# Wide attention layers in double slots of two head pairs, with the O product beside the scores

**Profile.** The page is one execution under the profiler, slowest core; times in us unless marked ns, Lnnn a source line. Parts: engine busy times, 40 slices in busy tenths (PEclk is TensorE's granted clock), DMA queues, the critical chain, the costliest instruction groups (busy, mean ns, idle before and its releaser), DMA issues. The chain is left out here.

```text
span 2109.8 us, 50608 instructions
## 1 busy us (share of the span) xinstructions
PE 1983.6 (94%) x18664; PEld 1642.0 (78%) x18664; DVE 1414.2 (67%) x2898; ACT 1276.3 (60%) x3249; POOL 562.3 (27%) x676
## 2 busy tenths in 40 slices
PE   7999996978999999999999999999999998899997
PEld 6777775977888888888777787877878876777786
DVE  4777875544545545555577887888788874677775
ACT  3777775545555555555556665666566653677775
POOL 3323320000000000000035755766666651000000
PEclk8999998999999999999999999999999998899999
DMA  5434442021000000000001000000000001344442
GB/s 165 154 125 139 145 131 101 7 73 38 16 8 9 15 9 8 15 9 8 16 1 51 10 15 11 9 10 17 9 10 10 9 1 34 108 131 131 124 124 70
DMA packets 72858, 109.63 MB, mean 52 GB/s; under 512 B 7052, under 2 KB 62508, under 8 KB 72620
## 3 DMA queue, kind: packets, MB, share of 16 engines
q1 hardware_dynamic: 72332, 105.88, 16.5%
q10 hardware_dynamic: 288, 0.51, 0.1%
HBM read 69.18 MB, written 37.19 MB: 50 GB/s over the span
## 5 line engine op out<-in xcount | busy, mean ns | idle before, releaser
L1516 ACT ACTIVATE wide_P<-PS,MX 100x361 f32<-100x361 f32 x512 | 288.3, 563 | 407.3 <-DVE MX L1634 407.3
L1634 DVE TENSOR_REDUCE MX<-PS 100x2 f32<-100x722 f32 x256 | 231.7, 905 | 148.0 <-PE PS L1386 146.5
L615 ACT ACTIVATE L_P<-PS,MX 100x361 f32<-100x361 f32 x512 | 252.7, 565 | 122.0 <-DVE MX L745 122.0
L745 DVE TENSOR_REDUCE MX<-PS 100x2 f32<-100x722 f32 x256 | 219.6, 899 | 45.2 <-PE PS L501 44.9
L1815 POOL TENSOR_TENSOR wide_AC<-wide_T,wide_COSM 128x362 f32<-128x362 f32 x128 | 130.1, 1016 | 336.3 <-ACT wide_T L1465 334.1
L513 PE MATMUL PP<-CON,L_P 100*128 100x100 f32 x1536 | 184.1, 257 | 26.4 <-DVE L_PT L752 17.5
L513 PEld LDWEIGHTS PP<-CON,L_P 100*128 100x128 f32 x1536 | 151.2, 144 | 48.4 <-ACT L_P L615 33.7
L1395 PE MATMUL PP<-CON,wide_P 100*128 100x100 f32 x1536 | 176.5, 251 | 0.0
L1395 PEld LDWEIGHTS PP<-CON,wide_P 100*128 100x128 f32 x1536 | 161.1, 142 | 9.0 <-issue 2.3
L1409 PE MATMUL PS<-wide_PT,wide_V 128*64 128x100 f32 (+1 forms) x3072 | 161.9, 254 | 0.0
L1409 PEld LDWEIGHTS PS<-wide_PT,wide_V 128*64 128x64 f32 (+1 forms) x3072 | 136.8, 137 | 31.0 <-issue 23.3
(11 more groups left out here) (242 smaller groups left out, 5355.2 us busy)
## 6 DMA issues: line engine op xcount, KB each, us to landing
strips<-L_KS SPq DMA_DIRECT2D x256, 90.5 KB
L_KA<-strips SPq DMA_DIRECT2D x64, 362.0 KB, 3.1
C<-ctx_t SPq DMA_DIRECT2D x32, 361.0 KB, 3.1
kept<-L_CTH SPq DMA_DIRECT2D x16, 361.0 KB, 4.7
kept<-L_CTL SPq DMA_DIRECT2D x16, 361.0 KB, 5.5
L_CTH<-kept SPq DMA_DIRECT2D x16, 361.0 KB, 4.2
L_CTL<-kept SPq DMA_DIRECT2D x16, 361.0 KB, 5.0
C<-in_ctx SPq DMA_DIRECT2D x8, 256.0 KB, 3.4
```

The costliest lines, as they stand in the source:

```text
L615: nc.scalar.activation(P[:, (4 * g + j) % 8, 0:SK], PSB[0:SQ, j, 0:SK], ACT.Exp, bias=MX[:, s % 2, 4 * q + j:4 * q + j + 1], scale=1.0).th ...
L745: nc.vector.tensor_reduce(MX[:, s % 2, 4 * q + 2 * i:4 * q + 2 * i + 2], PSB[0:SQ, 2 * i:2 * i + 2, 0:SK], AX.X, ALU.max, negate=True).the ...
L1516: nc.scalar.activation(P[:, (2 * g + i) % 4, 0:SK], PS_[i][0:SQ, 0:SK], ACT.Exp, bias=MX[:, s % 2, h:h + 1], scale=1.0, accum_out=DEN[:, s ...
L1634: nc.vector.tensor_reduce(MX[:, s % 2, 2 * p:2 * p + 2], PSB[0:SQ, 0:2, 0:SK], AX.X, ALU.max, negate=True).then_inc(Z["maxed"], 1)
```

**Old kernel.**

| what | value |
|---|---|
| time, median of 3 | 2117.78 us (2115.46 to 2123.31) |
| the profiled execution's own time | 2111.77 us |
| its span | 2109.8 us |
| granted TensorE clock, mean | 0.974 |
| TensorE matmuls busy | 1983.6 us (94%) |
| VectorE busy | 1414.2 us (67%) |
| ScalarE busy | 1276.3 us (60%) |
| GpSimd busy | 562.3 us (27%) |
| first score maximum of the wide stage | 481.4 us |
| last one | 1770.3 us |

**Reference program.**

```python
# L1, wide and plain                          # L2, wide and rotary
normed = x * rsqrt(mean(x**2) + EPS) * norm_w
q = split_heads(normed @ wq)                  # q = rope(x @ Wq) / sqrt(64)
k = split_heads(ctx @ wk)                     # k = rope(ctx @ Wk)
v = split_heads(ctx @ wv)
scores = einsum('bhqd,bhkd->bhqk', q, k)      # scores = where(mask, scores, -1e9)
attn = softmax(scores)
out = einsum('bhqk,bhkd->bqhd', attn, v)
x = x + out @ wo                              # then layer_norm(x)
```

**Change tried.** A slot becomes a double slot `d` of two pairs (4 in each step). TensorE computes the scores of both pairs, each in a set of banks of its own; then the O products (`weigh`) of the two pairs of the double slot before; then two K tiles; then it turns the first pair, does the `mid` products (V, R, O), turns the second pair and does the `late` ones (Q, X). The turned weights go back into the banks of the pair's own scores. The banks of `PP` become `PO` and the third of `BANKS`. Q tiles are spread so that every double slot has one, in odd and in even steps (four more places in `QH` and `QL`). `PT` has 4 places for 6. The context's split into high and low parts stands in double slot 1 for both halves, and on the two engines ahead of that slot's `mid` products, among which the O projection is. VectorE does both maxima first, then joins, K tiles, unloads; ScalarE all four exponentials first. A few buffers are merged to make room (`MF` into `MNEG`, `Y` into `XN`). The chunks of the L2 weights are split at other places.

```diff
-            BANKS = [*PJ, PSB[:, 3, :]]
-            PO = PSB[:, 2, :]
+            BANKS = [*PJ, PP[1]]
+            PO = PP[0]
...
-            QH, QL = local("QH", [128, 8, 2 * SQ], f32r), local("QL", [128, 8, 2 * SQ], f32r)
+            QH, QL = local("QH", [128, 12, 2 * SQ], f32r), local("QL", [128, 12, 2 * SQ], f32r)
...
+            def jobs_at(s, d):
+                first, mid, late = [], [], []
                 if s + 1 < NS:
-                    after_scores.append(("K", s + 1, p))
+                    first += [("K", s + 1, 2 * d), ("K", s + 1, 2 * d + 1)]
+                if s % 2 == 0 and s + 2 < NS:
+                    late.append(("Q", s + 2, 4 + d))
                 if s % 2 and s + 1 < NS:
-                    after_turn.append(("Q", s + 1, p))
...
+                    late.append(("Q", s + 1, d))
+                if s % 2 and d == 3 and s + 3 < NS:
+                    late.append(("X", s + 3, 0))
+                if d == 0 and s > 0:
+                    mid.append(("R", s - 1, 1))
+                if d == 0 and 0 < s < NS:
+                    mid.append(("V", s, 2))
+                if d == 1 and s > 0:
+                    mid.append(("O", s - 1, 0))
+                if d == 2 and s < NS:
+                    mid.append(("R", s, 0))
+                if d < 3 and s < NS:
+                    mid.append(("V", s, 3 + d))
+                if d >= 2 and s + 1 < NS:
+                    mid.append(("V", s + 1, d - 2))
+                return first, mid, late
...
+            def score_bank(g, i):
+                return PSB[:, 2 * (g % 2) + i, :]
...  TensorE, scores:
-                        if g:
-                            pe.wait_ge(Z["exped"], 2 * g)
+                        if g >= 2:
+                            pe.wait_ge(Z["unloaded_even"], g - 1)
+                            pe.wait_ge(Z["unloaded_odd"], g - 1)
...  TensorE, the order:
-                        if s < NS:
-                            scores(s, p)
-                        for key in after_scores:
+                        if s < NS:
+                            scores(s, 2 * d)
+                            scores(s, 2 * d + 1)
+                        if 1 <= G <= 4 * NS:
+                            weigh(2 * G - 2)
+                            weigh(2 * G - 1)
+                        for key in first:
                             job(key)
-                        if 1 <= g <= HP * NS:
-                            turn(g - 1)
-                        for key in after_turn:
+                        if s < NS:
+                            turn(2 * G)
+                        for key in mid:
                             job(key)
-                        if g % 2 and 3 <= g <= HP * NS + 1:
-                            weigh(g - 3)
-                            weigh(g - 2)
+                        if s < NS:
+                            turn(2 * G + 1)
+                        for key in late:
+                            job(key)
...  ScalarE, the order:
+                            for n in range(4):
+                                exponential(2 * G + n // 2, n % 2)
+                        for key in turns_of(G - 1):
+                            rotated_high(key)
+                        for key in first:
                             job(key)
+                        if s < NS:
+                            unload(2 * G)
+                        if d == 1 and s + 2 < NS:
+                            for k in range(KE):
+                                context_high(s + 2, k)
+                        for key in mid:
                             job(key)
+                        if s < NS:
+                            unload(2 * G + 1)
+                        for key in late:
+                            job(key)
...  VectorE, the order:
+                            maximum(2 * G)
+                            maximum(2 * G + 1)
+                        for key in turns_of(G - 1):
+                            join(key)
...
+                        for key in first:
+                            job(key)
+                        if s < NS:
+                            unload(2 * G)
+                        for key in turns_of(G - 1):
+                            rotated_low(key)
+                        if d == 1 and s + 2 < NS:
+                            for k in range(KE):
+                                context_low(s + 2, k)
+                        for key in mid:
+                            job(key)
+                        if s < NS:
+                            unload(2 * G + 1)
+                        if d == 0 and s:
                             scale(s - 1, 1)
+                        if d == 2 and s < NS:
                             scale(s, 0)
+                        for key in late:
                             job(key)
```

More of the change, by code:

```diff
@@ L1197, in jobs_at @@
[L1197 to L1207, removed]
@@ new lines, in jobs_at @@
+                if d == 1 and s > 0:
[7 more added lines that the diff above has]
+                return first, mid, late
+            SLOTS = [(s, d) for s in range(NS) for d in range(4)] + [(NS, 0), (NS, 1)]
+            FIRST = [("X", 0, 0)] + [("K", 0, p) for p in range(HP)] + [("Q", 0, p) for p in (4, 5, 6, 7, 0, 1, 2, 3)] + [("X", 2, 0)] + [("V", 0, c) for c in range(3)]
@@ L1216, in wide_layers, with q_slot, q_no, turns_of @@
             CHUNKS = [(0, "K", 0, 512), (0, "K", 512, 1024), (0, "Q", 0, 1024), (0, "V", 0, 512), (0, "V", 512, 1024),
-                      (1, "Q", 0, 1024), (1, "K", 0, 256), (1, "K", 256, 512), (1, "V", 0, 512), (1, "K", 512, 768), (1, "K", 768, 1024),
+                      (1, "Q", 512, 1024), (1, "Q", 0, 512), (1, "K", 0, 256), (1, "K", 256, 512), (1, "V", 0, 512), (1, "K", 512, 768), (1, "K", 768, 1024),
                       (1, "V", 512, 1024)]
[L1219 to L1225, removed]
+            CHUNKS_AT = {(13, 0): [5], (14, 0): [6], (14, 3): [7], (15, 0): [8], (15, 1): [9, 10], (15, 2): [11], (15, 3): [12]}
+            CHUNK_AFTER = {5: ("Q", 14, 7), 6: ("Q", 14, 3), 7: ("K", 15, 7), 8: ("K", 15, 7), 9: ("V", 15, 2), 10: ("K", 15, 7), 11: ("K", 15, 7),
+                           12: ("V", 15, 5)}
+            def q_slot(s, p):
+                return 4 + p if p >= 4 and s // 2 % 2 else p
+            def q_no(s, p):
+                return HP * (s // 2) + (p + 4) % 8 + 1
+            def turns_of(G):
+                if not 0 <= G < 4 * NS:
                     return []
-                after_scores, after_turn = jobs_at(*divmod(g, HP))
-                return [key for key in after_scores + after_turn if key in turn_no]
+                first, mid, late = jobs_at(*divmod(G, 4))
+                return [key for key in first + late if key in turn_no]
+            def score_bank(g, i):
+                return PSB[:, 2 * (g % 2) + i, :]
             def chunk_of(W, c):
@@ L1382, in scores @@
                             for n, r in halves:
-                                nc.tensor.matmul(PS_[n][0:SQ, 0:SKE], FILL[r, :], MNEG[r, v, :], start=True, stop=False)
+                                nc.tensor.matmul(score_bank(g, n)[0:SQ, 0:SKE], FILL[r, :], MNEG[r, v, :], start=True, stop=False)
                         for m, (Q_, K_) in enumerate(((QH, KH), (QH, KL), (QL, KH))):
                             for n, r in halves:
-                                last = nc.tensor.matmul(PS_[n][0:SQ, 0:SKE], Q_[r, p, q], K_[r, p, :], start=m == 0 and not rope(s), stop=m == 2)
+                                last = nc.tensor.matmul(score_bank(g, n)[0:SQ, 0:SKE], Q_[r, q_slot(s, p), q], K_[r, p, :], start=m == 0 and not rope(s), stop=m == 2)
                         last.then_inc(Z["scored"], 1)
@@ L1391, in turn @@
                             pe.wait_ge(Z["exped"], 2 * g + i + 1)
-                            if g:
-                                pe.wait_ge(Z[("unloaded_even", "unloaded_odd")[i]], g)
                             for t in range(KV_TILES):
-                                last = nc.tensor.transpose(PP[i][:, SQ * t:SQ * t + SQ], P[:, (2 * g + i) % 4, 128 * t:128 * t + 128], ident[0:SQ, 0:SQ])
+                                last = nc.tensor.transpose(score_bank(g, i)[:, SQ * t:SQ * t + SQ], P[:, (2 * g + i) % 4, 128 * t:128 * t + 128], ident[0:SQ, 0:SQ])
                             last.then_inc(Z["turned"], 1)
@@ L1410, in weigh @@
                                                         V[0:r, 1024 * c + 64 * h:1024 * c + 64 * h + 64],
-                                                        PT[0:r, (2 * g + i) % 6, SQ * c:SQ * c + SQ], start=c == 0, stop=c == KV_TILES - 1)
+                                                        PT[0:r, (2 * g + i) % 4, SQ * c:SQ * c + SQ], start=c == 0, stop=c == KV_TILES - 1)
                         last.then_inc(Z["weighed"], 1)
@@ L1416, in _ @@
                         job(key)
-                    for s, p in SLOTS:
-                        after_scores, after_turn = jobs_at(s, p)
```

(152 more changed lines are left out.)

32 lines of the change are left out of this document (12 added, 20 removed).

**Forecast.** The prediction took TensorE to bound the wide layers. From 2117.8 us it subtracted 32 for seams and 10 for score waits and added 7 for VectorE, giving 2083 us, range 2056 to 2112, with chances 0.80 faster, 0.10 same, 0.10 slower.

**Effect.** The edit saved 1.5% of the run time.

| what | before | after |
|---|---|---|
| time, median (4 runs each) | 2119.99 us (2115.46 to 2123.31) | 2083.47 us (2079.17 to 2085.13) |
| ratio, 95% interval | | 0.9845 (0.9818 to 0.9872) |
| span of the profiled execution | 2109.8 us | 2080.7 us |
| first score maximum of the wide stage | 481.4 us | 484.8 us |
| last one | 1770.3 us | 1735.1 us |

The kernel is 36.5 us faster. Nearly all of it lies in the wide stage: its last score maximum starts 35.2 us earlier, though its first starts 3.4 us later. The input of the third and fourth batch's Q tiles is now prepared ahead of it; the granted clock there was also lower (0.74 in the 39 us before it, for 0.84 in 37 us), and what each of the two costs isn't shown.

The account below looks back on a forecast made before the run.

Parts of the forecast that it names:

- Seams, not fewer products, as the source: TensorE in the wide layers: no product is removed, so the gain must come from seams between kinds of matmul and few waits.
- The price of a visit: TensorE's way to the scores and back: about 0.25 us beyond its work; 128 of 256 visits go, saving 32 us.
- Two sets of score banks: Scores waited 16.5 us for exponentials with a single set of banks; with two, about 10 us should go.
- VectorE's longer order: Rotary stretch: two maxima and up to three joins before the key banks are freed make TensorE wait in some slots, 7 us.
- The slack of VectorE: Rotary stretch: VectorE, in order and busy 476.00 of 580 us, has around 1 us to spare per double slot.
- A Q tile in every double slot: Wide stage: an even Q tile in every double slot also levels the batches; no size given.
- The strongest danger named: VectorE's and GpSimd's longer chain holds TensorE about 1 us in each of 64 rotary double slots: 64 us back, near 2140.

**Why the time came out where the prediction put it, and where its terms were off.**

**The main cause.** The change is 36.5 us faster because TensorE switches between whole tiles (128 x 128) and half ones (64 rows for the scores, 64 columns for the product of weights and values) less often: one visit to the scores for two pairs of heads in place of one visit for each. With one K tile put back between the two pairs' scores, and nothing else altered, the kernel took 2133.49 us, 50.0 us more than the change's 2083.47. The timeline shows 0.36 us of it in each double slot (two pairs of heads, 128 of them), in four steps that cost the same in every plain double slot and so are no waits; the rest are waits of other products and the change of weights. The changed kernel keeps 0.31 us of this in each double slot of the plain steps 2 to 13, where the granted clock was 1.00 before and after (471.2 us before, 456.2 after).

**Seams, not fewer products, as the source: right.** The wide stage shortened by 40 us (1301 to 1261); TensorE's busy time in it fell by 43.2 us with the same products, and its idle time rose by 3.2 us. Some 10 us of the stage's gain, by an estimate from the steps' lengths, are not seams: at the start of the stage the granted clock was 1.00 for 0.75 before, at the change of weights 1.00 for 0.94, with less idle time. The clock doesn't explain the 36.5 us, as its mean over the whole execution was the same (0.974 and 0.973).

**The price of a visit, 0.25 us or 32 us in all: too small.** For TensorE's way to the scores and back the prediction summed the first score step, the step out of the scores and the first key step. It left out the step into the scores: 0.26 us from a K step to a score step, where K steps follow each other at 0.17. With it, and each step read a little more closely, a visit costs 0.36 us, 46 us over 128 double slots; putting the visits back cost 50.0 us, 0.39 each, other waits included. This is the step that failed.

**Two sets of score banks should save 10 us of waits: not so by themselves.** In the old order of single slots, with only the bank scheme of the change, the kernel took 2166.09 us, 51 us more than before, as scores then wait for the unloads of turned weights. In the new order the scores' waits for exponentials, 16.5 us, are gone, more than the 10 us that were forecast; but R, the transposes of the inverse denominators, waits 14.2 us and V products wait 9.9 us for banks, and the idle time of the stage is no smaller (28.3 us before, 31.5 after).

**VectorE's longer order gives 7 us back: the direction was right, the product that waits was not named.** In the rotary steps idle time rose from 14.2 to 21.95 us. The largest part was R, 11.3 us, because VectorE computes the reciprocal behind joins that wait for GpSimd (8.1 us in the rotary steps). With the reciprocal put ahead of the joins the kernel took 2067.26 us, 16.2 us less than the change; idle time in the rotary steps fell to 15.3 us and the steps became 11.1 us shorter, and 3.2 us came in the last step, where the granted clock was 1.00 for 0.96. These waits are a main part of why the rotary steps gained 9 us where the plain ones gained 22. The slack of VectorE, put at around 1 us in a double slot, is larger by the prediction's own rows: 580 less 476 us is 104 us, over some 56 double slots 1.9 us each. So R's waits came from the order of VectorE's work, as that run shows, and not from a lack of time on it.

**A Q tile in every double slot levels the batches: right, and unpriced in the sum.** With all Q tiles back in the odd steps the kernel took 2099.47 us, 16.0 us more. Without a Q tile behind the second turn, the next scores come before their banks are unloaded: 0.14 us by the timeline in a plain double slot, and 4.7 us in all the plain steps; the rest arose in the rotary steps (9.1 us) and at the change of weights (4.3 us) and was not followed to its place.

**The sum.** That the forecast of 2083 us and the 2083.47 us measured agree so closely is luck, since their parts don't: the forecast had 32 us of pace and 3 us of waits saved, the trace shows 43.2 us of pace saved (some of it clock) and 3.2 us of waits added, and a start 3.4 us later; 43.2 - 3.2 - 3.4 is 36.6, in profiles whose whole spans differ by 29.1 only. The price of a visit that was too low was made up by waits that were forecast too small. The strongest danger named, about 1 us of waiting in each rotary double slot, didn't come: 21.95 us idle over 60 double slots is 0.37 us each. The effects of the experiments, each undone alone, don't add up to the gain (50.0 + 16.0 is more than 36.5), since they act on one order of work. The split of the context beside the O product wasn't tried apart, so what it does is open.

The Trainium skill, "TensorEngine Tiling (Array Packing)", section "Key Properties", says that a change of the tiling mode, and not a mere change of tile, drains TensorE. The traces agree as to the times: the second pair's scores, in the same form as the first's, follow them at 0.17 us, while a change of form takes 0.25 to 0.27; that TensorE is drained in it no row shows.

**What to carry to other kernels.**

Where TensorE is busy all the time and still the time is to fall, read its timeline from start to start and count the places where the tile's form changes: entry and exit both cost, and so do the first steps behind them, here 0.36 us a visit. TensorE's busy share doesn't show this: it is 94% before and after. Grouping the work by form pays, but the longer groups need something of TensorE's own to run while the last group's banks are unloaded, and each in-order engine has to be looked through for a short operation that the next product needs and that stands behind a long wait. A second set of buffers should be judged by when it is released in the order at hand, not by its number.

**What the runs showed of the hardware.**

The price of changing the tile's form, from the timelines: 0.26 us for 0.17 when 64-row score steps follow 128 x 128 products of 362 columns, 0.26 back, and the first step behind costs another 0.08 to 0.10 us. The first V step behind the transposes, which are no half tiles, is longer too (0.29 to 0.32 us for 0.23), so the part of the first step isn't tied to half tiles alone. A change of PSUM bank, of operands or a wait that is met already costs nothing that can be seen: the second pair of scores follows at 0.17 us. A wait of 0.1 to 0.2 us may show no idle TensorE at all. In the kernel with its Q tiles in odd steps, score steps that need banks whose unload had just ended came 0.27 us for 0.17 behind the step before; with the two pairs' scores apart, V products came 0.53 us for 0.29 behind R, 0.14 us after VectorE was done with their bank. The profile lists TensorE as busy throughout.
